# Eight-core vision block: convolution with standing weights, class token and guard rows put by ScalarE, a new instruction order

### What is the reference?

```python
# tok: patches of 16x16 pixels, 3 colours, 14x14 of them per 224x224 image
patches = x.reshape(B, 3, GRID, P, GRID, P).transpose(0, 2, 4, 1, 3, 5).reshape(B, NPATCH, 3 * P * P)
h = jnp.concatenate([cls, patches @ conv_w + conv_b], axis=1) + pos_embed      # 197 tokens of 128
for i in range(DEPTH):                                                        # 4 layers
    y = layernorm(h, ln1_w[i], ln1_b[i])
    qkv = (y @ qkv_w[i] + qkv_b[i]).reshape(B, NTOK, 3, HEADS, hd)            # 8 heads of 16
    q, k, v = qkv.transpose(2, 0, 3, 1, 4)
    attn = jax.nn.softmax(jnp.einsum('bhnd,bhmd->bhnm', q, k) * scale, axis=-1)
    h = h + (jnp.einsum('bhnm,bhmd->bhnd', attn, v).transpose(0, 2, 1, 3).reshape(B, NTOK, DIM) @ proj_w[i] + proj_b[i])
    y = layernorm(h, ln2_w[i], ln2_b[i])
    h = h + (jax.nn.gelu(y @ fc1_w[i] + fc1_b[i], approximate=False) @ fc2_w[i] + fc2_b[i])
h = layernorm(h, norm_w, norm_b)
h = jnp.concatenate([h, _L0_txt_ref(x_txt, L0_txt_p)], axis=1)   # tree positions of 77 text tokens
h = h + _L0_attn_ref(_layernorm(h, axis=-1), ...)                # joint attention with normalised q and k
h = h + _L0_ffn_ref(_layernorm(h, axis=-1), ...)                 # 8 experts, the best 2 weighed
```

### What was edited?

The weights of the convolution become the stationary operand and the 98 patches move; the product then has channels in partitions, so VectorE copies it to SBUF, two TensorE transposes per image turn it back, and VectorE adds the positions from there. The class token's row is computed with the positions, in rows 98 and up of the same tile, and a ScalarE activation writes it to h for all images. Guard rows go to eight rows of the query stack (rows 96 to 103; the stack is contracted over 104 rows rather than 114, for the maxima over 96 rather than 112), written by ScalarE from PSUM; the 16 transfers for them are gone. On ScalarE's queue the text tokens and positions are loaded before the small weights. The two table loads around the GELU become pieces of their own in the order. All five engine lists have a new order (about 1,900 lines of the diff; the parts at the start and one step are shown).

```diff
+    patches = [ph.sb(f"patches{p}", [D, 2 * TP]) for p in range(2)]
+    patches_copied, patches_turned = ph.sem("patches_copied"), ph.sem("patches_turned")
...
-        act.dma_start(first[:, 0, :], A["L0_tok_cls_token"][0]).then_inc(first_in, 16)
-        act.dma_start(first[:, 1, :], position[0:1, :]).then_inc(first_in, 16)
-        act.dma_start(pos[:, :, :], position[1:NT, :].rearrange("(c p) d -> p c d", c=2)).then_inc(pos_in, 16)
-        act.dma_start(conv_bias[:, :], row(A["L0_tok_conv_b"], TP)).then_inc(pos_in, 16)
+        act.dma_start(pos[0:TP, :, :], position[1:NT, :].rearrange("(c p) d -> p c d", c=2)).then_inc(pos_in, 16)
+        act.dma_start(conv_bias[0:TP, :], row(A["L0_tok_conv_b"], TP)).then_inc(pos_in, 16)
+        act.dma_start(conv_bias[TP:CP, :], A["L0_tok_cls_token"][0]).then_inc(pos_in, 16)
+        for c in range(2):
+            act.dma_start(pos[TP:CP, c, :], position[0:1, :]).then_inc(pos_in, 16)
...
-        act.wait_ge(cls_ready, 1)
-        act.dma_start(C.h[TP:TP + 1, :, 0, :], cls[:, :, :]).then_inc(cls_out, 16)
+        act.wait_ge(pos_ready, 1)
+        act.activation(C.h[96:CP, :, 0:2, :], pos[96:CP, :, :].unsqueeze(1).broadcast_to([CP - 96, NB, 2, D]), ACT.Copy)\
+           .then_inc(cls_out, 1)
...
     def position_and_cls():
-        dve.wait_ge(first_in, 32)
-        dve.tensor_tensor(cls[:, :, :], first[:, 0:1, :].broadcast_to([1, NB, D]),
-                          first[:, 1:2, :].broadcast_to([1, NB, D]), ALU.add).then_inc(cls_ready, 1)
-        dve.wait_ge(pos_in, 32)
-        dve.tensor_tensor(pos[:, :, :], pos[:, :, :], conv_bias[:, :].unsqueeze(1).broadcast_to([TP, 2, D]),
+        dve.wait_ge(pos_in, 80)
+        dve.tensor_tensor(pos[:, :, :], pos[:, :, :], conv_bias[:, :].unsqueeze(1).broadcast_to([CP, 2, D]),
                           ALU.add).then_inc(pos_ready, 1)
+
+    def patches_out(n):
+        dve.wait_ge(embedded, 2 * n + 2)
+        if n >= 2:
+            dve.wait_ge(patches_turned, n - 1)
+        dve.tensor_copy(patches[n % 2][:, :], patch_bank[:, 0:2 * TP]).then_inc(patches_copied, 1)
 
     def add_position(n):
         if n == 0:
             dve.wait_ge(set_up, H_ZERO)
-            dve.wait_ge(pos_ready, 1)
-        dve.wait_ge(embedded, 2 * n + 2)
-        dve.tensor_tensor(C.h[0:TP, n, 0:2, :], patch_bank[0:TP, 0:2 * D].rearrange("p (c d) -> p c d", c=2),
-                          pos[:, :, :], ALU.add).then_inc(added, 1)
+            dve.wait_ge(cls_out, 1)
+        dve.wait_ge(patches_turned, n + 1)
+        dve.tensor_tensor(C.h[0:TP, n, 0:2, :], patch_bank[0:TP, TURNED_AT:TURNED_AT + 2 * D].rearrange("p (c d) -> p c d", c=2),
+                          pos[0:TP, :, :], ALU.add).then_inc(added, 1)
...
-            pe.wait_ge(added, n)
+            pe.wait_ge(patches_copied, n)
         pe.wait_ge(copied, 2 * n + c + 1)
         for x in range(HP):
-            mm = pe.matmul(patch_bank[0:TP, c * D:(c + 1) * D],
-                           img[n % BUFS][:, 7 * c:7 * c + 7, x:x + PT * (GRID - 1) + 1:PT], w[:, x, :],
+            mm = pe.matmul(patch_bank[:, c * TP:(c + 1) * TP], w[:, x, :],
+                           img[n % BUFS][:, 7 * c:7 * c + 7, x:x + PT * (GRID - 1) + 1:PT],
                            start=(x == 0), stop=(x == HP - 1))
         mm.then_inc(embedded, 1)
+
+    def turn_patches(n):
+        if n == 0:
+            pe.wait_ge(set_up, IDENT_READY)
+        else:
+            pe.wait_ge(added, n)
+        pe.wait_ge(patches_copied, n + 1)
+        for c in range(2):
+            mm = pe.transpose(patch_bank[0:TP, TURNED_AT + c * D:TURNED_AT + (c + 1) * D],
+                              patches[n % 2][:, c * TP:(c + 1) * TP], C.ident[:, :])
+        mm.then_inc(patches_turned, 1)
...
-    def store_guard(i):
-        p, q = i % 2, i % STACKS
-        sp.wait_ge(g_ready, i + 1)
-        sp.dma_start(qst[q][GUARD:GUARD + 2, :, :].bitcast(F32), gmax[p][:, :].bitcast(F32)).then_inc(guarded[p], 16)
...
+    def gelu_table(i):
+        act.preload_act_table_set("gelu_and_others")
+
+    def exponential_table(i):
+        act.preload_act_table_set("natural_log_exp_and_others")
+
     def hidden(i):
         p, l = i % 2, i // NB
-        act.preload_act_table_set("gelu_and_others")
         act.wait_ge(up, i + 1)
         if i >= 2:
             act.wait_ge(down, i - 1)
         for f in range(2):
             act.activation(mid[p][:, f, :], up_bank[:, f * NTP:(f + 1) * NTP], ACT.Gelu,
                            bias=C.by_column[:, 4 + f, l:l + 1]).then_inc(gelued, 1)
-        act.preload_act_table_set("natural_log_exp_and_others")
 
     def guard(i):
-        p, k = i % 2, i // 2
+        q4 = i % STACKS
         act.wait_ge(gT, i + 1)
-        if i >= 2:
-            act.wait_ge(guarded[p], 16 * k)
-        act.activation(gmax[p][:, :], av_bank[0:HEADS, turned_cols], ACT.Copy).then_inc(g_ready, 1)
+        if i >= STACKS:
+            act.wait_ge(s_sum, 8 * (i - STACKS) + 8)
+        else:
+            act.wait_ge(C.set_up, FIRST_REST + 2 * i + 1)
+        act.activation(qst[q4][GUARD:GUARD + HEADS, :, :],
+                       av_bank[0:HEADS, turned_cols].unsqueeze(1).broadcast_to([HEADS, PAIRS, NTP]), ACT.Copy)\
+           .then_inc(g_ready, 1)
...
-            pe.wait_ge(guarded[p], 16 * k + 16)
+            pe.wait_ge(g_ready, i + 1)
         if 8 * i + u >= 2:
             pe.wait_ge(exped, 8 * i + u - 1)
         for j in range(2):
             mm = pe.matmul(score_bank[u % 2][0:nk, j * NTP:(j + 1) * NTP],
-                           kst[q4][0:GUARD + 2, j, g, c_ * CP:c_ * CP + nk], qst[q4][0:GUARD + 2, g, :],
+                           kst[q4][0:GUARD + HEADS, j, g, c_ * CP:c_ * CP + nk], qst[q4][0:GUARD + HEADS, g, :],
...
                 M.load_first_image(0)
                 M.load_convolution(0)
                 M.load_first_image(1)
-                M.load_image(1)
-                M.load_image(2)
-                load_row_biases(sp, C, A)
-                M.load_image(3)
+                for u in range(1, 4):
+                    M.load_image(u)
                 L.stack_high(0)
                 L.stack_low(0)
-                load_layer_weights(sp, C, A)
-                L.store_guard(0)
+                load_row_biases(sp, C, A)
                 L.stack_high(1)
                 L.stack_low(1)
+                load_layer_weights(sp, C, A)
                 L.stack_high(2)
                 L.stack_low(2)
-                L.store_guard(1)
...
             @block.vector
             def _(dve):
                 M.zero_gap(0)
+                M.first_turned_weights()
+                M.walk_tokens()
                 M.zero_keys(0)
                 M.zero_gap(2)
                 M.position_and_cls()
-                M.walk_tokens()
-                M.first_turned_weights()
+                M.zero_keys(1)
+                M.patches_out(0)
+                M.tree_matrices()
                 M.add_position(0)
+                L.first_statistics(0)
                 M.copy_small()
-                L.first_statistics(0)
+                M.copy_known(0)
                 L.first_norm(0)
-                M.tree_matrices()
-                M.zero_keys(1)
+                M.patches_out(1)
+                M.add_position(1)
+                L.first_statistics(1)
+                L.low_parts(0)
+                L.first_norm(1)
+                M.patches_out(2)
+                M.add_position(2)
+                M.copy_known(1)
+                L.first_statistics(2)
+                M.zero_keys(2)
+                L.low_parts(1)
+                for u in range(0, 3):
+                    L.maximum(0, u)
+                M.copy_known(2)
+                L.values_with_bias(0)
+                L.maximum(0, 3)
+                L.maximum(0, 4)
+                M.copy_known(3)
+                for u in range(5, 8):
+                    L.maximum(0, u)
+                L.first_norm(2)
+                M.patches_out(3)
...
             @block.scalar
             def _(act):
                 act.preload_act_table_set("natural_log_exp_and_others")
+                M.load_tokens()
+                M.load_positions()
                 M.load_small()
-                M.load_positions()
+                M.right_halves(0)
                 M.query_key_biases_by_side()
-                M.load_tokens()
-                M.right_halves(0)
                 M.store_cls()
                 M.right_halves(1)
+                M.copy_squares(0)
                 L.first_scaled(0)
                 L.high_parts(0)
                 M.right_halves(2)
-                for u in range(0, 3):
+                L.first_scaled(1)
+                M.right_halves(3)
...
+                L.exponential(3, 4)
+                L.exponential(3, 5)
                 L.high_parts(5)
-                for u in range(4, 7):
-                    L.exponential(3, u)
+                L.exponential(3, 6)
                 L.second_scaled(2)
+                L.gelu_table(2)
```

(176 more changed lines are left out.)

1081 lines of the change are left out of this document (510 added, 571 removed).

### Where does the old version spend its time?

The page is one execution under the profiler, slowest core; times in us unless marked ns, Lnnn a source line. Parts: engine busy times, 40 slices in busy tenths (PEclk is TensorE's granted clock), DMA queues, the critical chain, the costliest instruction groups (busy, mean ns, idle before and its releaser), DMA issues.

```text
span 365.5 us, 8071 instructions; the slowest of 8 cores (357.5 to 365.5 us)
## 1 busy us (share of the span) xinstructions
PE 326.0 (89%) x2879; PEld 265.9 (73%) x2879; DVE 265.8 (73%) x937; ACT 210.9 (58%) x431; POOL 111.3 (30%) x199
## 2 busy tenths in 40 slices
PE   0778998999899998989889879989899899999995
PEld 0768894876777676757767667776677799998994
DVE  6426646676887778858667766977866789999993
ACT  3114442677977987978568756766635245534431
POOL 8110110223252224552352241365665503110000
PEclk9976998699999999999889989999999999999999
DMA  6981732444515321121021112000000303041400
GB/s 123 144 125 49 209 105 73 123 112 97 177 36 149 76 64 41 34 69 47 24 69 62 35 42 70 1 4 2 1 2 1 126 0 126 2 140 17 125 16 17
DMA packets 31410, 24.98 MB, mean 68 GB/s; under 512 B 6138, under 2 KB 30051, under 8 KB 30857
## 3 DMA queue, kind: packets, MB, share of 16 engines
q1 hardware_dynamic: 30891, 24.28, 25.8%
q10 hardware_dynamic: 478, 0.17, 0.2%
HBM read 14.01 MB, written 0.60 MB: 40 GB/s over the span
## 4 chain that ended last, share of the span: by engine, by line
PE 42%; issue 17%; SPq 10%; POOL 9%; DMA 9%; DVE 8%; ACT 3%; POOLq 0%; DVEq 0%
PE bank L1459 7%; PE bank L1468 7%; SPq L528 6%; DMA kst<-att_parts 4%; PE bank L786 3%; PE bank L1219 3%; SPq L521 3%; DMA h<-emb_cls 3%; PE bank L803 3%; PE bank L824 3%; PE bank L774 2%; PE bank L350 2%; DVE att_xm L671 2%; DMA emb_img<-in_x_dram 2%; DVE att_negm L595 2%
## 5 line engine op out<-in xcount | busy, mean ns | idle before, releaser
L595 DVE TENSOR_REDUCE att_negm<-bank 99x2 f32<-99x394 f32 x128 | 68.8, 560 | 16.4 <-PE bank L786 15.7
L701 ACT ACTIVATE att_E<-bank 99x396 f32<-99x396 f32 (+1 forms) x128 | 59.0, 500 | 19.5 <-PE bank L774 17.1
L786 PE MATMUL bank<-kst,qst 112*99 112x396 f32 x128 | 50.1, 416 | 7.5 <-DMA kst<-att_parts 5.0
L774 PE MATMUL bank<-qst,kst 114*99 114x198 f32 (+1 forms) x256 | 49.7, 291 | 0.8 <-DMA qst<-att_gmax 0.3
L774 PEld LDWEIGHTS bank<-qst,kst 114*99 114x99 f32 (+1 forms) x256 | 37.4, 177 | 6.6 <-DMA qst<-att_gmax 1.9
L350 PE MATMUL bank<-emb_w,emb_img 112*98 112x128 f32 x128 | 25.7, 370 | 11.2 <-DMA emb_w<-in_L_tok_conv_w_dram 11.2
L786 PEld LDWEIGHTS bank<-kst,qst 112*99 112x99 f32 x128 | 21.4, 175 | 19.0 <-DMA kst<-att_parts 8.5
L350 PEld LDWEIGHTS bank<-emb_w,emb_img 112*98 112x98 f32 x128 | 24.3, 270 | 11.3 <-DMA emb_w<-in_L_tok_conv_w_dram 11.2
L552 POOL TENSOR_TENSOR att_ve<-att_mv,eps 99x2 f32<-99x2 f32 x16 | 3.4, 212 | 92.4 <-DVE att_mv L609 92.4
L803 PE MATMUL bank<-att_E,vblk 98*32 98x198 f32 (+1 forms) x512 | 28.6, 341 | 0.2
L803 PE MATMUL bank<-att_E,oblk 98*32 98x198 f32 (+1 forms) x512 | 28.5, 340 | 0.0
(11 more groups left out here) (218 smaller groups left out, 812.6 us busy)
## 6 DMA issues: line engine op xcount, KB each, us to landing
qst<-att_parts SPq DMA_DIRECT2D x48, 99.0 KB, 2.6
kst<-att_parts SPq DMA_DIRECT2D x96, 49.5 KB, 2.4
tail_spread<-weights_dram SPq DMA_DIRECT2D x4, 1096.0 KB, 5.8
emb_img<-in_x_dram SPq DMA_DIRECT2D x9, 196.0 KB, 8.0
tail_ew<-in_L_ffn_w_dram SPq DMA_DIRECT2D x1, 1024.0 KB
tail_ew<-in_L_ffn_w_dram SPq DMA_DIRECT2D x2, 512.0 KB
emb_img<-in_x_dram SPq DMA_DIRECT2D x6, 98.0 KB, 4.8
layers_w_qkv<-in_L_tok_qkv_w_dram SPq DMA_DIRECT2D x1, 576.0 KB
```

What stands on the lines that cost most here:

```text
L595: dve.tensor_reduce(negm[p][:, c_, g::PAIRS], src, AX.X, ALU.max, negate=True).then_inc(maxed, 1)
L701: act.activation(E[c_][0:nk, g, :, :], score_bank[u % 2][0:nk, 0:2 * NTP].rearrange("p (j t) -> p j t", j=2), ACT.Exp, scale=HD ** -0.5).t ...
L774: mm = pe.matmul(score_bank[u % 2][0:nk, j * NTP:(j + 1) * NTP], kst[q4][0:GUARD + 2, j, g, c_ * CP:c_ * CP + nk], qst[q4][0:GUARD + 2, g, :],
L786: pe.matmul(max_bank[u % 2][0:CP, 0:2 * NTP], qst[q4][0:GUARD, g, c_ * CP:(c_ + 1) * CP], kst[q4][0:GUARD, :, g, :], start=True, stop=True ...
```

### How fast was the old version?

| | |
|---|---|
| time, median of 3 runs | 366.87 us (363.44, 366.87, 367.12) |
| the profiled execution's own time | 367.32 us |
| its span, slowest of 8 cores | 365.5 us (the cores: 357.5 to 365.5) |
| PE busy | 326.0 us (89%) |
| PE weight loads | 265.9 us (73%) |
| DVE busy | 265.8 us (73%) |
| ACT busy | 210.9 us (58%) |
| POOL busy | 111.3 us (30%) |
| granted TensorE clock, mean of a core | 0.956 to 1.000 |

### What was predicted before the run?

The prediction took TensorE to bound the kernel in the layers, busy 326.0 of 365.5 us. It summed 366.9 - 3 (start) - 1 (guard rows) - 2 (order) = 360.9 us, predicting 361 us, range 353 to 367 us.

### What happened to the run time?

Run time went up by 2.1%.

| | before | after |
|---|---|---|
| time, median | 366.34 us (4 runs, 363.44 to 367.12) | 373.27 us (4 runs, 372.89 to 373.91) |
| span of the slowest core, profiled execution | 365.5 us | 371.1 us |
| PE busy | 326.0 us | 334.5 us |
| DVE busy | 265.8 us | 274.5 us |
| ACT busy | 210.9 us | 219.9 us |

The ratio is 1.0206, with a 95% interval of 1.0147 to 1.0265: 2% slower, where 1.6% faster had been forecast. Every ratio here sets fast runs of a kernel against fast runs of the kernel before from the same session (median 366.2 us beside the first four experiments, 364.7 and 365.6 us beside the later ones), since the chip also has a slower state.

A forecast was written before the change was run, and what follows sets the result against it.

The forecast's parts named there:

- the term for the convolution: Start, eight halves: 3.7 us each before, about the same after; nothing or up to 2 us gained, eaten by transposes.
- The turning back: Start, TensorE: the transposes that turn the convolution's product back cost 2.4 us for four images.
- The gain at the start: Start: removing the class token's transfer saves about 4.2 us, copy and transposes cost some 1.0 us; 3 us gained.
- The 1 us for the guard rows: Guard rows: 16 transfers go, and with their issue gone from the queue 1 us is gained.
- a gain of 2 us: New order of the engine lists: takes 2 us of TensorE's 28 us idle after its first matmul, an assumption.
- The named way to the other side: Convolution: strided patches move slower by a third of 3.7 us per half, guards delay exponentials; 373 us. Slower by over 1%: 0.09.

The follow-up runs named there:

- the first four experiments: After with old order behind the layers, 1.0119; before with new order there, 1.0144; all new pieces in old order, 1.0237; after with old convolution, 1.0016.
- the later ones: After with nothing turned back, 1.018; with 22 idle transposes ahead, 1.0294; with 54, 1.0333; with old convolution and 54 ahead, 1.0031.

### Why was the prediction wrong?

**The main cause.** The convolution with standing weights makes the kernel slower. With the patches standing again and all else new, the kernel took 367.0 us, a ratio to before of 1.0016 (0.9982 to 1.0051), against 373.27 us and 1.0206 (1.0147 to 1.0265) with the change whole. With all new pieces in the old order it took 374.43 us, 1.0237 (1.0169 to 1.0305), so the order as a whole is not the cause.

**The step that failed** was the term for the convolution: "I expect about the same, worth nothing or up to 2 us over eight halves, which the transposes' 2.4 us for four images eat again". It stood at nothing in the sum, and the old convolution alone gave back 6.3 us. A half is the 16 matmuls over half an image; its price was right and the conclusion wrong. At the same level of TensorE's clock the two forms do cost the same: 3.7 us at the lower level, 2.85 us against 2.8 to 2.96 us at the upper. But of the 64 half images of the chip, each with its 16 matmuls in the profile, 30 ran under 3 us before the change and 6 after it. The prediction took 3.7 us from the start of the old kernel and did not ask when the old kernel leaves that price. From the first matmul of the convolution to the last patches in h it takes 41.4 us before and 48.8 us after, 40.7 us with the old convolution and all else new. TensorE's busy time for the convolution's matmuls is only part of that: 26.0 us before, 28.4 us after (median of the cores). Once TensorE is slow, so is all that stands between the halves: four bf16 matmuls of 77x77 took 0.47 us instead of 0.32 us.

**That TensorE stays longer at its lower level with the new form is shown by two pairs of runs.** In the first, the weights stand and nothing is turned back: the first six halves took 3.6 to 3.7 us on every core and 10 of 64 were under 3 us, against 30 of 64 with the old convolution in the same order. In the second, 54 idle transposes stood ahead of the whole change and of its variant with the old convolution, so that on five and on four of the eight cores TensorE was at its upper level when the first patches came. With the weights standing, the first half took 2.85 to 2.94 us on those five and the third and fourth took 3.71 and 3.62 us on all eight: 376.67 us. With the patches standing, the fourth half was back at 2.85 to 3.23 us on all cores: 366.25 us. The Trainium skill, "TensorE: Matmul & The Clock Gate", section "What's actually happening", says that "the default state is throttled, and activity releases the throttle". The traces agree for the start, where in both forms the first half without work ahead took 3.6 to 3.7 us. Why the new form gets the upper level back later is left open: from 20 to 30 us TensorE of the slowest core was 9.9 us busy, and slow all the while.

**The turning back was costed right by its busy time and short by its waits.** The eight transposes took 1.8 to 2.6 us, where 2.4 us were forecast. But between two images the chain runs through the copy, the transposes and the addition, and TensorE waits: 0.52 us for the addition ahead of the fourth image on the slowest core. With copies and transposes left out the last patches were in h 4.1 us sooner (44.7 us behind the start of the convolution instead of 48.8 us), and the time was 1.018 of before (1.0145 to 1.0215) instead of 1.0206. How the loss divides between the form and the turning is not settled: by the moment of the last patches it is half and half (4.0 and 4.1 us), while the times give the form the larger part, as 1.018 stands far nearer to 1.0206 than to the 1.0016 with the old convolution.

**The gain at the start was there, and small.** The forecast took 4.2 us for the class token's transfer and set 1.0 us against it for the copy and the transposes of the first image, so 3 us in all. From the first matmul of the convolution to the first statistics it takes 13.2 us before (mean of the cores). With the old convolution and all else new it is 10.1 us, 3.1 us less; with the whole change it is 12.2 us, so 1.0 us is left of the forecast's 3.

**The 1 us for the guard rows is not in the time.** It was counted for the 16 transfers that go. TensorE's matmuls waited 0.3 us for that transfer before and 0.4 us for ScalarE's write after (slowest core). Their waits for the key stacks did fall, from 3.7 to 6.2 us over the cores to 1.8 to 3.4 us with all new pieces in the old order. But in that kernel it took 205.6 us from the last patches in h to the last MLP matmul of the layers, against 205.0 us before, so no gain came out of it.

**The order was taken as a gain of 2 us, and is none.** In the layers it does gain: from the last patches to the last MLP matmul it takes 205.0 us before, 200.0 us after and 200.1 us with the old convolution in the new order, but 205.6 us with all new pieces in the old order. These are medians over the cores of one profiled execution each, and such an execution is good to a few us. Behind the layers the new order lengthens it: 103 us before, 107.8 to 109.1 us after, on every core. The old kernel with the new order in that part alone took 371.4 us, 1.0144 (1.009 to 1.0198) of its own time; the new kernel with the old order there came down to 370.45 us. In the traces, work of TensorE that had filled its waits for VectorE is moved away there, TensorE pauses, and its granted clock falls to 0.50 between 278 and 282 us (core 5); four matmuls of 128x274 took 2.12 us instead of 1.09 us. The stretch up to the first matmul of the experts, in which this is seen, makes up 4.0 of the 5 to 6 us; no run puts the moved work back alone, so this cause is argued and not shown. So gain and loss of the order about cancel, and the convolution's loss is what is left.

**The named way to the other side gave the right time by luck.** It had 373 us from patches that are slower to move with a stride, by a third of each half. They are not: a half takes 2.85 us with the patches moving and 2.8 to 2.96 us with the weights moving at the upper level, and 3.7 us in both forms at the lower.

### What carries over to other kernels?

A matmul's price in the profile is the price at one level of TensorE's clock. Before an operation is exchanged, look at the rows of an untouched matmul around it: if its duration changes over the stretch, cost both levels, and count how many of its instructions run at which in the new form; here only a run could tell. When an order is changed with it, compare marks on all cores, since a gain in front and a loss behind can cancel in the total. Here the part behind the layers took 102.9 to 103.2 us on the eight cores before and 107.8 to 109.1 us after.

### What did the runs show of the hardware?

- The granted clock of the records does not always tell the level. In the kernel after, core 5 has 1.00 in every stretch from 10 to 60 us, while two transposes took 0.52 us and a half 3.7 us; in the run with 54 transposes ahead, core 0 took the same 3.62 to 3.73 us with 0.50 on record. The Trainium skill, "TensorE: Matmul & The Clock Gate", section "Seeing it yourself", says that on trn2 the clock gate's trace events have been observed to be unreliable. These rows agree; durations of unchanged matmuls were the better witness.

Stretch 20 to 30 us, first the kernel after on core 5, then the run with 54 transposes and the new convolution on core 0 (busy us by engine, granted clock, DMA share, GB/s):

```profile
20.00:30.00 10.00, 9.90 (x59) 9.28 (x58) 3.35 (x16) 1.25 (x3) 0.91 (x2) 1.00 0.40 62
```

```profile
20.00:30.00 10.00, 9.89 (x56) 9.46 (x56) 3.32 (x16) 1.25 (x3) 0.92 (x2) 0.50 0.43 61
```

- Loads of 98 patches with a stride took 241 to 290 ns, loads of 128 weight columns without one 186 to 339 ns. At its best the wider load was the shorter one.
- Three VectorE normalisations (L1088) took 2.47 us in the kernel after, from 276.6 us, while GpSimd ran two additions of 99x384 over them, and TensorE then waited 0.82 us for the last; the three before them took 0.86 us. In the old kernel with the new order behind the layers it was 2.48 us and a wait of 1.28 us, in the old kernel 0.86 us (core 5 each). The Trainium skill, "GPSIMD Engine Reference", section "1. Specifications", says that GpSimd's SBUF interfaces are shared with VectorE, with contention for VectorE's instructions of two SBUF inputs or in a two-port mode. The rows can be that, but no run here takes the additions away.
